# One-pass graph attention on one core: ScalarE takes the multiplication of values by weights for two of a turn's eight pairs

## The chip, the core and the metric

The kernel runs on one core of a Trainium2 chip. The metric is the device time of one execution in microseconds (us); three runs of the kernel before are shown, and one more execution was taken with the hardware profiler. Engines are named as in the profile: PE is TensorE's matmuls, PEld its weight loads, DVE is VectorE, ACT is ScalarE, POOL is GpSimd, SP is SyncE, which issues most transfers.

## The reference

Four graph layers follow each other on 6250 nodes with 256 features and 100000 edges that are sorted by destination; after each the result is added to its input and normalised. Only the third layer is touched here. It is an attention over edges with 8 heads of 32 features:

```python
Q = (x @ Wq).reshape(n, H, D)
K = (x @ Wk).reshape(n, H, D)
V = (x @ Wv).reshape(n, H, D)
scores = jnp.einsum('ehd,ehd->eh', Q[dst], K[src]) * SCALE
attn_max = jnp.zeros((n, H), scores.dtype).at[dst].max(scores)
w = jnp.exp(scores - attn_max[dst])
attn_sum = jnp.zeros((n, H), w.dtype).at[dst].add(w)
w = w / (attn_sum[dst] + 1e-08)
msg = V[src] * w[:, :, None]
out = jnp.zeros((n, H, D), msg.dtype).at[dst].add(msg)
```

The change concerns the line that makes `msg`. The rest of that layer is a product with `Wo`, two normalisations and a feed-forward block.

## The kernel before

The attention stage goes over the edges once. A visit is 128 edges of one tile of 128 destination nodes; 16 visits make a turn, in eight pairs k = 0 to 7, and there are 52 turns. For each edge a row of 512 numbers (key, then value) is gathered from `kv_table` into one of 48 slots in SBUF: three sets of 16, used in rotation, in the tiles that the program calls X and arena. A turn lives through three steps: in step n (the steps are written out by `steps_of`), turn n is gathered and scored ("main"), turn n-1 has its maxima and weights found ("links"), and turn n-2 has its values weighted and summed ("sums"). All engines have one program each, in order, and wait for each other through counting semaphores. What they do in a step:

- POOL (`gathers`, L1319): for each half of the turn three steps ahead in slots, that is, of turn n+1 during step n, it waits until PE has blended that half of turn n-2 (semaphore `blended`), copies eight columns of indices (L1324) and issues eight indirect gathers of 256 KB (L1328).
- SP (`turn_loads`, L1356): for each pair it waits for `pairs_ready`, which PE sets after a lookup, and loads two query tiles of 128 KB (L1365). After the third pair's loads, by its own count, it issues three small tables (`penalties`, L1351 and L1353) and the 512 KB row of node numbers of a later turn (`node_row`, L1344), which waits for ACT's `show`.
- PE: in each pair `lookups` (L1392) spreads the queries of a pair ahead to its edges, `blend` (L1426) sums the weighted values of two visits into PSUM, `chain` (L1402 to L1412) turns scores and spreads maxima.
- ACT: `show` second half (L1455), `hot` (L1469, L1473: one-hot rows of turn n-1 in the slots' key part), `nodes_of` (L1449), `refs` (L1478), `show` first half of the next turn (L1455, L1460), `weights` (L1485 to L1495: the exponentials, written into the last eight columns of each row's key part, and the factor by which the running sum is rescaled).
- DVE (`step`, L1612): `scaled` (L1574, L1576: rescale one tile of the running sum), and then for each pair k: `weigh` (L1592, values times weights of two visits at once, 128x512), `add` of an earlier visit's sum (L1585), `multiply` (L1602, keys times queries, which waits for the gathered half at k = 0 and k = 4), another `add`, `reduce` (L1610), and at k = 1, 2, 3 and 5 a piece of `links_of` (scans, transposes; at k = 5 the subtraction L1561 that lowers the scores).

The order of the pair in DVE's program is this:

```python
for k in range(PAIRS):
    if sums:
        weigh(old, k)
        if k > 0:
            add(old, tile, 2 * k - 2)
    if main:
        multiply(now, k)
    if sums and k > 0:
        add(old, tile, 2 * k - 1)
    if main:
        reduce(now, k)
```

Of the kernel before, what the change touches and what calls it, by code (L numbers as in the profile page):

```python
# [21 lines left out]
ACT = mybir.ActivationFunctionType  # L22
# [8 lines left out]
D = 256  # L31
# [12 lines left out]
HEADS = 8  # L44
# [55 lines left out]
def build_program(nc, a, out, last_stage=99):  # L100
    ctx = ExitStack()
    with ctx:
# [319 lines left out]
        PIECES = 16 * GTURNS + 16  # L422
        QUERY_BASE = 16 * GTURNS + 16
        queries_asked = sem("queries_asked")
        SEG_BASE = 16 * GTURNS + 16
        KV_ROWS = [16 * HALF * len(range(g, TURNS, 3)) for g in range(3)]
        idx_set = sem("idx_set")
# [953 lines left out]
        def attention_tensor(pe):  # L1381

            def lookups(turn_, k):
                n = turn_[1]
                if k % 4 == 0:
                    pe.wait_ge(nodes_shown, at(turn_, 2, k // 4 + 1))
                pe.wait_ge(pair_used, at(turn_, PAIRS, k + 1))
                visits = [n * U + 2 * k + u for u in range(2)]
                for v in visits:
                    pe.wait_ge(q_in[v % QR], turn_[0] * (16 * (3 * U // QR)) + (16 * (v // QR) + 16 + QUERY_BASE))  # L1390
                for u, v in enumerate(visits):
                    m = pe.matmul(bank[1 + (n * PAIRS + k) % 3][:, u * D:(u + 1) * D], nodesT[:, 2 * k + u, :], q_ring[v % QR],  # L1392
                                  start=True, stop=True)
                m.then_inc(pairs_ready, 1)

            def chain(turn_, k):
                n = turn_[1]
                if k == 0:
                    pe.wait_ge(scores_done, at(turn_, PAIRS, PAIRS))
                    pe.wait_ge(fall_kept, at(turn_, 1, 1))  # L1400
                    pe.sem_inc(transposes_asked, 1)
                    pe.matmul(bank[0][:, 0:P], scores_now[n % 3], ident[:, 0:P], start=True, stop=True)  # L1402
                    pe.matmul(bank[0][:, P:2 * P], scores_now[n % 3], anti, start=True, stop=True).then_inc(scores_turned, 1)
                if k == 4:
                    pe.wait_ge(turn_refs, at(turn_, 1, 3 + 1))
                    pe.sem_inc(transposes_asked, 1)
                    pe.matmul(bank[0][:, 2 * P:3 * P], seg_refs, ident[:, 0:P], start=True, stop=True).then_inc(seg_turned, 1)
                if k == 6:
                    pe.wait_ge(refs_kept, at(turn_, 1, 1))
                    pe.wait_ge(last_kept, at(turn_, 1, 1))  # L1410
                    pe.matmul(bank[0][:, 3 * P:3 * P + HEADS], ones[0:1, :], edge_refs[0:1, 0::U], start=True, stop=False)
                    pe.matmul(bank[0][:, 3 * P:3 * P + HEADS], minus_last, last_refs, start=False, stop=True  # L1412
                              ).then_inc(fall_ready, 1)

            def blend(turn_, k):
                n = turn_[1]
                if k == 0:
                    pe.wait_ge(weights_set, at(turn_, 2, 2))
                if k % 4 == 0:
                    pe.wait_ge(hot_built, at(turn_, 2, k // 4 + 1))  # L1420
                pe.wait_ge(weighed, at(turn_, PAIRS, k + 1))
                for u in range(2):
                    v = 2 * k + u
                    pe.wait_ge(blend_added, at(turn_, U, v + 1))
                    row = slots(n, v, 1)[:, 0, :]
                    pe.matmul(bank[4 + v % 4][:, 0:AW], row[:, 0:P], row[:, D - HEADS:2 * D], start=True, stop=True  # L1426
                              ).then_inc(blended, 1)

            def step(now, main, links, sums):
                for k in range(PAIRS):  # L1430
                    if main and k < PAIRS - 1:
                        lookups(now, k + 1)
                    elif main and now[1] < TURNS - 1:
                        lookups(before(now, -1), 0)
                    if sums:
                        blend(before(now, 2), k)
                    if links:
                        chain(before(now, 1), k)

            pe.sem_inc(blended, 3 * U)  # L1440
            pe.sem_inc(pairs_ready, 3)
            lookups((0, 0), 0)
            steps_of(step)

        def attention_scalar(act):
# [34 lines left out]
            def weights(turn_):  # L1480
# [13 lines left out]
                act.wait_ge(sums_scaled, at(turn_, 2, 2))  # L1494
                act.activation(scale_now[n % 3], fall, ACT.Exp, scale=first_now[n % 3]).then_inc(scale_set, 1)  # L1495

            def step(now, main, links, sums):
                if main:
                    show(now, 1)
                if links:  # L1500
                    hot(before(now, 1))
                if main and now[1] < TURNS - 1:
                    nodes_of(before(now, -1))
                if links:
                    refs(before(now, 1))
                if main and now[1] < TURNS - 1:
                    show(before(now, -1), 0)
                if links:
                    weights(before(now, 1))
# [9 lines left out]
        def attention_vector(v, st, regs):  # L1519

            def links_of(turn_, k):
                g = turn_[1] % 3
                fwd_pen, bwd_pen = seg_pen[g][:, 0, :], seg_pen[g][:, 1, :]
                fwd, bwd = bank[0][:, 0:P], bank[0][:, P:2 * P]
                a_f, pen0, a_b, pen1 = (seg_lvl[g][LEVEL, n * U:(n + 1) * U] for n in range(4))

                def two(x):
                    return x.unsqueeze(1).to_broadcast([97, 2, U])

                if k == 1:  # L1530
                    v.wait_ge(scores_turned, at(turn_, 1, 1))
                    v.wait_ge(seg_pen_in[g], turn_[0] * 48 + (SEG_BASE + 48 * (turn_[1] // 3 + 1)))
                    v.tensor_tensor_scan(seg_fwd[:, 0:P], fwd_pen, fwd, -BIG, ALU.add, ALU.max)
                    st.link(v.tensor_tensor_scan(seg_bwd[:, 0:P], bwd_pen, bwd, -BIG, ALU.add, ALU.max))
                    v.transpose(ends_f, seg_fwd[:, P - 1:P + 31])
                    st.link(v.transpose(ends_b, seg_bwd[:, P - 1:P + 31]))
                if k == 2:
                    for n in range(2):
                        cut = slice(n * U, (n + 1) * U)
                        v.tensor_tensor_scan(lev_f[LEVEL, n, 2:U + 2], a_f, ends_f[LEVEL, cut], lev_f[LEVEL, n, 1:2],  # L1540
                                             ALU.add, ALU.max)
                        m = st.mark(v.tensor_tensor_scan(lev_b[LEVEL, n, 0:U][:, ::-1], a_b[:, ::-1], ends_b[LEVEL, cut][:, ::-1],
                                                         -BIG, ALU.add, ALU.max))
                    st.reached(m)
                    v.tensor_tensor(links_f[LEVEL, :].rearrange("p (n v) -> p n v", n=2), lev_f[LEVEL, :, 1:U + 1], two(pen0), ALU.add)
                    st.link(v.tensor_tensor(links_b[LEVEL, :].rearrange("p (n v) -> p n v", n=2), lev_b[LEVEL, :, 1:U + 1], two(pen1),
                                            ALU.add))
                    v.transpose(cols_f, links_f[:, :])
                    v.transpose(cols_b, links_b[:, :])
                    st.link(v.tensor_copy(lev_f[LEVEL, :, 1], lev_f[LEVEL, :, U + 1]))  # L1550
                if k == 3:
                    v.tensor_tensor_scan(seg_fwd[:, 0:P], fwd_pen, fwd, cols_f[:, 0:1], ALU.add, ALU.max)
                    st.link(v.tensor_tensor_scan(seg_bwd[:, 0:P][:, ::-1], bwd_pen, bwd, cols_b[:, 0:1], ALU.add, ALU.max))
                    if turn_[1] > 0:
                        v.wait_ge(seg_turned, at(turn_, 1, 0))
                    v.scalar_tensor_tensor(out=seg_refs, in0=seg_fwd[:, 0:P], scalar=0.0, in1=seg_bwd[:, 0:P], op0=ALU.max,
                                           op1=ALU.max).then_inc(turn_refs, 1)
                if k == 5:
                    v.wait_ge(refs_kept, at(turn_, 1, 1))
                    scores = scores_now[g]  # L1560
                    v.tensor_tensor(scores, scores, edge_refs, ALU.subtract).then_inc(scores_lower, 1)  # L1561
# [50 lines left out]
            def step(now, main, links, sums):  # L1612
# [2 lines left out]
                    tile = scaled(old)  # L1615
                for k in range(PAIRS):
                    if sums:
                        weigh(old, k)
                        if k > 0:
                            add(old, tile, 2 * k - 2)  # L1620
                    if main:
# [841 lines left out]
```

## Time and profile before

| what | us |
|---|---|
| median of three runs | 8110.27 (8105.77 to 8110.56) |
| the profiled execution's own time | 8118.92 |
| its span, first to last instruction | 8117.2 |
| PE / DVE / ACT / POOL busy over the span | 6157.8 / 4622.0 / 2221.0 / 1863.2 |
| first and last `weigh` (L1592) of the attention stage | 4814.2 and 6179.1 |

The attention stage is about a sixth of the span. Times in the rows below are microseconds from the span's start; in a timeline row the second number is the duration, and a bracket gives the idle time of that engine before the row and what ended it. A row of a transfer's issue is marked SPq. The profile infers what ended a wait from semaphore events.

### The profile page before, as it was taken

What the parts mean: (1) busy time and instruction counts of PE and PEld (TensorE: products, weight loads), DVE (VectorE), ACT (ScalarE), POOL (GpSimd) and SP (SyncE); (2) the same over time, 40 slices, a digit from 0 to 9 for tenths busy, and PEclk for the clock granted to TensorE, in tenths of its full rate; (3) what the DMA queues carried; (4) which work ended last, traced back from release to release, by engine and by line L of the source; (5) the groups of instructions that cost most, each with busy time, mean ns of one, the idle gap of its engine ahead of it and who ended that gap; (6) DMA issues with size and microseconds to landing.
All of it is one profiled execution on the core that took longest, in us unless ns stands there. A gap on an engine that the chain in (4) does not pass through costs nothing.

```text
span 8117.2 us, 148281 instructions
## 1 busy us (share of the span) xinstructions
PE 6157.8 (76%) x35779; PEld 4459.2 (55%) x35780; DVE 4622.0 (57%) x12390; ACT 2221.0 (27%) x5372; POOL 1863.2 (23%) x2226
## 2 busy tenths in 40 slices
PE   5466666799986899979999776666666746777776
PEld 4111111487876797858878565555454634444444
DVE  8899999512122212151111659898998565666666
ACT  0266666400000101020000134444442212333333
POOL 0100000000000000000000146656661006777750
PEclk9555555798988898979999989999998877777778
DMA  2244444354978693525555178888883004444431
GB/s 58 72 134 132 132 133 132 137 202 155 337 286 331 279 367 139 202 73 195 202 185 202 64 243 262 263 259 264 260 261 99 0 10 114 127 127 125 127 93 57
DMA packets 675537, 1387.77 MB, mean 171 GB/s; under 512 B 149277, under 2 KB 523085, under 8 KB 623818
## 3 DMA queue, kind: packets, MB, share of 16 engines
q1 hardware_dynamic: 565232, 1053.06, 36.9%
q0 software_dynamic: 107904, 330.32, 13.5%
q10 hardware_dynamic: 2178, 2.08, 0.1%
q14 instruction: 164, 1.34, 0.1%
q8 instruction: 59, 0.97, 0.0%
HBM read 1183.73 MB, written 202.18 MB: 171 GB/s over the span
## 4 chain that ended last, share of the span: by engine, by line
PE 41%; DVE 20%; issue 15%; DMA 10%; DVEq 5%; POOL 5%; ACT 2%; SPq 1%; ACTq 0%; POOLq 0%
PE bank L1049 24%; PE bank L1150 4%; DMA ACC<-joins_d 4%; PE bank L2011 4%; POOL X L1328 2%; DMA X<-kv_table,arena 2%; DVE arena L875 2%; DVE arena L902 2%; DVE ACC L2158 2%; POOL arena L1328 1%; PE bank L1131 1%; DMA arena<-kv_table,arena 1%; DVE arena L648 1%; ACT arena L871 1%; PE bank L1977 1%
## 5 line engine op out<-in xcount | busy, mean ns | idle before, releaser
L1049 PE MATMUL bank<-arena 128*128 128x384 bf16 (+2 forms) x9800 | 1340.7, 297 | 144.4 <-DVE arena L1021 114.4
L1096 DVE TENSOR_REDUCE node_max<-bank 128x128 f32<-128x384 f32 (+2 forms) x392 | 169.6, 433 | 2090.6 <-PE bank L1054 2090.6
L1049 PEld LDWEIGHTS bank<-arena 128*128 128x128 f16 x9800 | 1168.1, 145 | 301.6 <-DVE arena L1021 115.9
L1049 PE MATMUL bank<-arena,ACC 128*128 128x384 bf16 (+2 forms) x9800 | 1054.6, 269 | 99.0 <-DMA ACC<-joins_d 48.5
L856 PE MATMUL bank<-arena 128*128 128x392 f16 x1568 | 776.1, 504 | 387.6 <-DVE arena L875 240.0
L1049 PEld LDWEIGHTS bank<-arena,ACC 128*128 128x128 f16 x9800 | 957.0, 149 | 188.9 <-issue 54.0
L1174 ACT ACTIVATE arena<-bank 128x256 f32<-128x256 f32 (+3 forms) x600 | 202.9, 338 | 2644.5 <-PE bank L1131 2433.9
L1950 POOL DMA_INDIRECT arena<-xp_table,arena x832 | 839.5, 1009 | 264.2 <-issue 254.8
L871 ACT CAST arena<-bank 128x392 f16<-128x392 f32 x1568 | 751.2, 487 | 456.6 <-DVE arena L902 214.4
L1167 POOL COPY arena<-ACC 128x256 f32 (+3 forms) x250 | 80.6, 324 | 3358.6 <-DVE ACC L1100 2766.0
L2011 PE MATMUL bank<-arena 128*128 128x258 f32 x1664 | 665.7, 534 | 224.8 <-DVE ACC L2158 181.3
L856 PEld LDWEIGHTS bank<-arena 128*128 128x128 f16 x1568 | 164.0, 105 | 990.5 <-DVE arena L875 538.3
L2011 PEld LDWEIGHTS bank<-arena 128*128 128x128 f32 x1664 | 378.5, 257 | 396.4 <-issue 244.0
L875 DVE TENSOR_SCALAR arena<-arena,ACC 128x441 f16<-128x441 f16 x1576 | 527.5, 335 | 92.7 <-issue 91.5
L902 DVE TENSOR_TENSOR arena<-arena 128x392 f16<-128x392 f16 x1568 | 565.9, 361 | 7.1
L2158 DVE TENSOR_TENSOR ACC<-ACC,bank 128x258 f32 x832 | 352.5, 424 | 266.1 <-PE bank L2011 158.5
L1328 POOL DMA_INDIRECT arena<-kv_table,arena x424 | 418.8, 988 | 159.7 <-issue 116.5
L1426 PE MATMUL bank<-X 128*128 128x264 f32 x816 | 246.5, 427 | 246.6 <-DVE X L1592 145.3
L1328 POOL DMA_INDIRECT X<-kv_table,arena x408 | 396.0, 970 | 158.3 <-issue 115.9
L1131 PE MATMUL bank<-ident,arena 128*128 128x128 f32 (+2 forms) x950 | 250.8, 327 | 236.5 <-POOL arena L1167 127.9
L1167 POOL COPY arena<-X 128x256 f32 x150 | 60.1, 402 | 1582.7 <-DMA counts_d<-arena 1234.3
L857 PE MATMUL bank<-arena 128*128 128x49 f16 x1568 | 388.2, 248 | 0.0
(423 smaller groups left out, 9238.5 us busy)
## 6 DMA issues: line engine op xcount, KB each, us to landing
arena<-counts_d SPq DMA_DIRECT2D x200, 1568.0 KB, 6.1
ACC<-counts_d SPq DMA_DIRECT2D x200, 1568.0 KB, 7.0
counts_d<-arena SPq DMA_DIRECT2D x1568, 98.0 KB, 1.7
arena<-seqb_d SPq DMA_DIRECT2D x105, 512.0 KB, 6.1
dlast<-q_table SPq DMA_DIRECT2D x278, 128.0 KB
X<-q_table SPq DMA_DIRECT2D x278, 128.0 KB
norm_work<-q_table SPq DMA_DIRECT2D x138, 128.0 KB
ACC<-q_table SPq DMA_DIRECT2D x138, 128.0 KB
```

What stands on the lines that cost most here:

```text
L856: pe.matmul(bank[j % 4][:, 0:EXT], lo_now[:, j, :], hi_now[:, j, 0:EXT], start=True, stop=True)
L857: m = pe.matmul(bank[4 + b][:, 0:TILES], lo_now[:, j, :], hi_now[:, j, EXT:HW_], start=(j == 0), stop=(j == U - 1), skip_group_check=True)
L871: act.copy(staged_c[:, j % NSLOT, :], bank[j % 4][:, 0:EXT]).then_inc(counts_staged, 1)
L875: v.tensor_scalar(hi_now[:, (j + ahead) % U, 0:HW_], iota_hi[:, 0:HW_], hi_tab[:, ds(i * U + (j + ahead), 1)], None, ALU.is_equal).then_in ...
L902: v.tensor_tensor(current[:, j * EXT:(j + 1) * EXT], staged_c[:, j % NSLOT, :], current[:, ds(prev[j] * EXT, EXT)], ALU.add).then_inc(curr ...
L1049: m = pe.matmul(got[:, 0:3 * w], weights[:, s, :], hsplit[:, s * 3 * w:(s + 1) * 3 * w], start=(s == 0), stop=(extra_rows and s == TILES - 1))
L1131: m = pe.transpose(bank[u][0:kw, k * P:(k + 1) * P], pre[:, u, k * kw:(k + 1) * kw], ident[:, 0:P])
L1150: m = pe.matmul(bank[2 + u + 2 * (n // 2)][:, (n % 2) * w_out:(n % 2 + 1) * w_out], turned[0:kw, u, k, :], wt(k), start=(k == 0), stop=(k ...
L1328: nc.gpsimd.indirect_dma_start(slots(n, h * HALF + j, 1)[:, 0, :], None, kv_table, bass.IndirectOffsetOnAxis(idx_ahead[:, lo + j:lo + j + ...
L1950: nc.gpsimd.indirect_dma_start(ring3[:, s, 0:GW], None, xp_table, bass.IndirectOffsetOnAxis(idx48[:, s:s + 1], 0)).then_inc(half_in[2 * c ...
L2011: pe.matmul(bank[4 + k % 4][:, 0:RW], oh16[:, k, :], ring3[:, c * U + k, :], start=True, stop=True).then_inc(product3, 1)
L2158: v.tensor_tensor(acc, acc, bank[4 + k % 4][:, 0:RW], ALU.add).then_inc(added3, 1)
```

## The change

`weigh` of pairs 4 and 6 leaves DVE. A new function of the same name on ACT does it for both visits of those pairs, head by head: 2 x 2 x 8 = 32 instructions a turn, each a Copy of 128x32 with a scale that is read per partition from the weight column, in place, each counting up a new semaphore `act_weighed`. It stands in ACT's step between `show` and `hot`. PE's `blend` waits for `act_weighed` in these pairs, and for `weighed` with the other six counted anew. The subtraction of `links_of` moves from the end of pair 5 to the end of pair 6. No transfer and no matmul is added, removed or moved in its own engine's program.

```diff
+        act_weighed = sem("act_weighed")
+        ACT_PAIRS = (4, 6)
...
-                pe.wait_ge(weighed, at(turn_, PAIRS, k + 1))
+                if k in ACT_PAIRS:
+                    pe.wait_ge(act_weighed, at(turn_, 32, 16 * (ACT_PAIRS.index(k) + 1)))
+                else:
+                    pe.wait_ge(weighed, at(turn_, PAIRS - 2, k + 1 - sum(o < k for o in ACT_PAIRS)))
...
+            def weigh(turn_):
+                act.wait_ge(weights_set, at(turn_, 2, 2))
+                for k in ACT_PAIRS:
+                    for u in range(2):
+                        row = slots(turn_[1], 2 * k + u, 1)[:, 0, :]
+                        for h in range(HEADS):
+                            value = row[:, D + h * HD:D + (h + 1) * HD]
+                            act.activation(value, value, ACT.Copy, scale=row[:, D - HEADS + h:D - HEADS + h + 1]
+                                           ).then_inc(act_weighed, 1)
+
             def step(now, main, links, sums):
                 if main:
                     show(now, 1)
+                if sums:
+                    weigh(before(now, 2))
                 if links:
                     hot(before(now, 1))
...
-                if k == 5:
+                if k == 6:
                     v.wait_ge(refs_kept, at(turn_, 1, 1))
...
-                        weigh(old, k)
+                        if k not in ACT_PAIRS:
+                            weigh(old, k)
```

On ACT, where one step passes to the next in the middle of the stage, the order before is this (L1489 to L1495 are the end of `weights`, L1455 is `show`, L1469 and L1473 are `hot`, L1449 is `nodes_of`, L1478 is `refs`):

```order
L1489 ACTIVATE moments<-bank 128x8
L1491 COPY moments<-moments 128x8
L1495 ACTIVATE node_max<-moments 128x8
L1455 ACTIVATE arena<-arena,ones 128x1024
L1469 ACTIVATE X<-iota,dloc 128x128 x8
L1473 ACTIVATE X<-X,ones 128x8x128
L1469 ACTIVATE X<-iota,dloc 128x128 x8
L1473 ACTIVATE X<-X,ones 128x8x128
L1449 ACTIVATE arena<-arena,small 128x2048
L1478 COPY moments<-bank 128x128
```

and with the change, where L1509 is the new multiplication and the other line numbers are 5 higher than before:

```order
L1494 ACTIVATE moments<-bank 128x8
L1496 COPY moments<-moments 128x8
L1500 ACTIVATE node_max<-moments 128x8
L1460 ACTIVATE arena<-arena,ones 128x1024
L1509 ACTIVATE arena<-arena 128x32 x32
L1474 ACTIVATE X<-iota,dloc 128x128 x8
L1478 ACTIVATE X<-X,ones 128x8x128
L1474 ACTIVATE X<-iota,dloc 128x128 x8
L1478 ACTIVATE X<-X,ones 128x8x128
L1454 ACTIVATE arena<-arena,small 128x2048
L1483 COPY moments<-bank 128x128
```

The 32 instructions stand in front of `hot`, so `hot`, `nodes_of` and `refs` come behind them.

On DVE, from the reduce of pair 5 to the weigh of pair 7, the order before is this (ISA and TENSOR_LOAD rows set up addresses of tiles):

```order
L1610 TENSOR_REDUCE dlast<-arena 128x2x8
L1561 TENSOR_TENSOR dlast<-dlast,moments 128x128
L1592 TENSOR_TENSOR X<-X 128x2x256
L1585 ISA
L1585 TENSOR_TENSOR ACC<-ACC,bank 128x264
L1602 TENSOR_TENSOR arena<-bank,arena 128x2x256
L1585 ISA
L1585 TENSOR_TENSOR ACC<-ACC,bank 128x264
L1610 TENSOR_REDUCE dlast<-arena 128x2x8
L1565 TENSOR_LOAD tile_of
L1566 ISA
L1592 TENSOR_TENSOR X<-X 128x2x256
```

and with the change, 17 lines further down in the file:

```order
L1627 TENSOR_REDUCE dlast<-arena 128x2x8
L1602 ISA
L1602 TENSOR_TENSOR ACC<-ACC,bank 128x264
L1619 TENSOR_TENSOR arena<-bank,arena 128x2x256
L1602 ISA
L1602 TENSOR_TENSOR ACC<-ACC,bank 128x264
L1627 TENSOR_REDUCE dlast<-arena 128x2x8
L1582 TENSOR_LOAD tile_of
L1583 ISA
L1578 TENSOR_TENSOR dlast<-dlast,moments 128x128
L1609 TENSOR_TENSOR X<-X 128x2x256
```

The weigh of pair 6 is gone (that of pair 4 likewise, further up), and the subtraction stands behind the reduce of pair 6 and not behind that of pair 5.

## Rows read from the trace of the kernel before

**Rows 1.** Busy time by stretch: us, busy (instructions) by engine, PEclk, DMA share, GB/s.

```profile
5400.00:5600.00 200.00, 134.88 (x552) 99.22 (x552) 180.68 (x448) 95.68 (x215) 120.88 (x135) 0.96 0.82 265
```

**Rows 2.** Waits, 4700 to 6200: engine, line, releaser, us in total, times, longest.

```profile
ACT moments L1478 <- PE bank L1407: 549.8, 52, 13.0
...
DVE X L1602 <- DMA X<-kv_table,arena: 67.7, 34, 8.4
...
DVE arena L1602 <- DMA arena<-kv_table,arena: 32.2, 18, 3.7
```

**Rows 3.** Timeline, a turn: DVE, POOL, ACT and SP at the points named.

```profile
5404.56 0.69 DVE L1602 TENSOR_TENSOR arena<-bank,arena 128x512 f32<-128x512 f32 x1 [1.51 <-DMA arena<-kv_table,arena]
...
5415.32 0.19 POOL L1324 COPY arena<-idx_tab 128x8 int32 x1 [3.94 <-PE bank L1426]
...
5418.99 0.27 ACT L1478 COPY moments<-bank 128x128 f32<-128x128 f32 x1 [10.35 <-PE bank L1407]
...
5421.76 0.28 DVE L1561 TENSOR_TENSOR dlast<-dlast,moments 128x128 f32<-128x128 f32 x1
...
5422.30 0.90 SPq L1365 DMA_DIRECT2D X<-q_table  x2
...
5424.74 0.30 ACT L1495 ACTIVATE node_max<-moments 128x8 f32<-128x8 f32 x1
...
5424.95 1.13 ACT L1455 ACTIVATE arena<-arena,ones 128x1024 f32<-128x1024 bf16 x1
...
5425.12 0.95 POOL L1328 DMA_INDIRECT X<-kv_table,arena  x1 [0.30 <-issue]
...
5425.99 2.43 ACT L1469 ACTIVATE arena<-iota,dloc 128x128 f32<-128x128 f32 x8
...
5426.25 0.34 SPq L1344 DMA_DIRECT2D arena<-seqb_d  x1
5426.51 0.19 POOL L1324 COPY arena<-idx_tab 128x8 int32 x1 [0.45 <-PE bank L1426]
...
5428.30 0.42 DVE L1574 TENSOR_TENSOR ACC<-ACC,node_max 128x256 f32 x1 [0.33 <-DVE ACC L1585]
...
5431.60 0.69 DVE L1602 TENSOR_TENSOR X<-bank,X 128x512 f32<-128x512 f32 x1 [2.19 <-DMA X<-kv_table,arena]
```

**Rows 4.** Groups by line and form, 4700 to 6200: count, busy us, mean ns, idle before.

```profile
L1592 DVE TENSOR_TENSOR arena<-arena 128x512 f32<-128x512 f32 x212 | 145.5, 687 | 1.9
...
L1473 ACT ACTIVATE arena<-arena,ones 128x1024 f32<-128x1024 f32 x53 | 60.9, 1148 | 1.7
```

**Rows 5.** Timeline of a turn in which POOL pauses behind its first gather.

```profile
4935.70 0.94 POOL L1328 DMA_INDIRECT X<-kv_table,arena  x1 [1.50 <-issue]
...
4943.15 0.34 SPq L1344 DMA_DIRECT2D arena<-seqb_d  x1
...
4943.20 0.95 POOL L1328 DMA_INDIRECT X<-kv_table,arena  x1 [0.30 <-issue]
...
4949.26 0.69 DVE L1602 TENSOR_TENSOR X<-bank,X 128x512 f32<-128x512 f32 x1 [2.60 <-DMA X<-kv_table,arena]
```

**Rows 6.** Timeline, last gather and its multiply: first and last of 47 turns.

```profile
4865.10 0.95 POOL L1328 DMA_INDIRECT X<-kv_table,arena  x1 [0.30 <-issue]
...
4869.97 0.69 DVE L1602 TENSOR_TENSOR X<-bank,X 128x512 f32<-128x512 f32 x1 [0.58 <-DMA X<-kv_table,arena]
...
6091.36 0.94 POOL L1328 DMA_INDIRECT X<-kv_table,arena  x1 [0.30 <-issue]
...
6097.49 0.69 DVE L1602 TENSOR_TENSOR X<-bank,X 128x512 f32<-128x512 f32 x1 [1.82 <-DMA X<-kv_table,arena]
```

**Rows 7.** The same pair in the last of the nine turns with POOL's pause.

```profile
6011.69 0.94 POOL L1328 DMA_INDIRECT X<-kv_table,arena  x1 [0.30 <-issue]
...
6018.20 0.69 DVE L1602 TENSOR_TENSOR X<-bank,X 128x512 f32<-128x512 f32 x1 [3.41 <-DMA X<-kv_table,arena]
```

**Rows 8.** Instructions on the gathered table: count, duration ns min/median/max, first and last start.

```profile
L1328 POOL DMA_INDIRECT X<-kv_table,arena x408: 941/946/1477, 4782.8 to 6091.4; - x136
```

## The prediction

> **What bounds the kernel now.** Only the attention stage is touched, so I read that stage. First the busy time by stretch [rows 1]: in 200 us in the middle of it VectorE works 180.68 us, 90%, and ScalarE 95.68 us, 48%. That looks like a stage bound by VectorE, with ScalarE to spare, and 90% is the trap. Second the waits [rows 2]: VectorE waits 34 + 18 = 52 times, once in each of the 52 turns, 67.7 + 32.2 = 99.9 us in all, and always for the gather, in front of a multiply L1602. Third the timeline, which shows what this wait is part of [rows 3]. The multiply of pair 0 starts at 5404.56. VectorE then runs without a gap through pairs 0 to 3, PE blends pair 3, and only then does POOL, idle for 3.94 us, begin the next turn's first half with its copy at 5415.32: 10.76 us. It issues eight gathers, the last at 5425.12: 9.80 us. That one lands in time for the next multiply of pair 0 at 5431.60: 6.48 us. The sum, 27.04 us, is the turn, and it closes on itself. I formed these three pieces for the 47 turns from 4869.97 to 6097.49 (the ends are [rows 6]). The first is 10.75 to 10.78 us in 42 of them and 11.06 at most. The second is 9.8, or 11.0 in the nine turns in which POOL pauses behind its first gather for 1.50 us and not 0.30 [rows 5, 7]. The third is 4.57 to 7.31, mean 5.87. The mean turn is 26.66 us. **So the loop that sets the time is blend of pair 3, gather of a half, pairs 0 to 3, blend of pair 3. VectorE's pairs 4 to 7 are not in it;** they run while the gather is under way, and at their end VectorE waits 1.8 us on average.
>
> **The change part by part.** *VectorE.* It takes out two of the eight weigh instructions per turn, 2 x 0.687 = 1.37 us [rows 4], 104 in all. Both stood in pairs 4 and 6, outside the loop. What hides them is the gather. Without them VectorE comes to the multiply of pair 0 1.37 us earlier and waits about 3.1 us where it waited 1.8. Credit in the loop: nothing. The second half's gather gains little as well: POOL is only 0.45 us from being ready for it when pair 7 is blended [rows 3].
>
> *ScalarE.* No row shows a 128x32 Copy, so I bound it. One instruction over 1024 elements takes 1.148 us [rows 4], and the same 1024 elements in eight take 2.43 us L1469 in [rows 3], so a further instruction costs (2.43 - 1.148) / 7 = 0.183 us. The 32 new ones cover 1024 elements as well: 1.148 + 31 x 0.183 = 6.8 us per turn. The upper end is the pace of the 128-element ones, 32 x 2.43 / 8 = 9.7 us. I take 6.8, since the elements are a quarter. They go in front of the one-hot rows, which have a whole turn until PE reads them, and the time comes out of the 10.35 us for which ScalarE waits in front of L1478 [rows 3], 549.8 / 52 = 10.6 on average [rows 2]. At 6.8 some 3 us of that wait are left; at 9.7 it is just used up. Nobody waits for pair 4's values either: they are ready 3.4 us after ScalarE's show ends at 5426.08, and PE wants them half a turn later. Cost: nothing.
>
> *The subtraction.* It goes from 5421.76 to about 5423.0 (one reduce, a multiply and two adds later, two weighs earlier). Behind it hangs the scale factor, ready at 5425.04, which VectorE reads at 5428.30 [rows 3]. Even if all 1.3 us are passed on, 5426.3 stands against a read at about 5427.1. Nothing.
>
> *The transfers: the one place with a price.* What is late next is the landing, and it depends on what else moves then. Pairs 4 to 7 go faster, so PE's lookups, and SP's loads that wait for them, come earlier against gathers that keep their times. The loads are 128 KB query tiles, the tables and the 512 KB row L1344. SP runs without a pause from 5422.30 to 5426.25 [rows 3], started by the lookup of pair 7, behind one removed weigh less the path through PE: 0.65 us earlier. ScalarE's show, for which L1344 waits too, comes out 0.65 earlier as well. The last query loads in that stretch come behind both removed weighs, up to 1.1 us. Mean: 0.73 us.
>
> What that costs the trace has tried out. In the nine turns with POOL's pause the last seven gathers come 1.2 us late, while SP's loads keep their time: L1344 is issued level with the last gather (4943.15 and 4943.20, [rows 5]), where normally it comes 1.13 to 1.3 us after it (5426.25 and 5425.12, [rows 3]). From the last gather to the multiply these nine take 6.45 us on average (6.06 and 6.51 at their ends, [rows 5, 7]), the other 38 take 5.73 (4.87 and 6.13 at their ends, [rows 6]). So 1.22 us of lead cost 0.72 us, with a standard error near 0.18. For 0.73 us I take 0.72 x 0.73 / 1.22 = 0.43 us per turn. The bounds are nothing (the pause itself could be the cause, or scatter) and the whole 0.72. It counts for turns 3 to 51, whose gathers run beside a shortened second half: 49 x 0.43 = **+21 us**, between 0 and 35.
>
> *The end of the stage.* After the last gather nothing of the loop is left, and VectorE and PE take turns. Three second halves lose 1.37 us each, but the scores, weights and ScalarE's multiplications of the last turn follow each other there: -4.1 to +3. I take one of the three, -1.4 us.
>
> **Sum.** The profiled execution took 8118.92, 8.65 us above the median. 8118.92 + 21 - 1.4 = 8138.5 on its terms, and **8130 us** against the median of 8110.27, +0.24%. About 0.2%, 16 us, is what a measurement of this kernel can tell from no change.
>
> **Rivals.**
>
> *A: the landing doesn't care.* Then all is hidden and only the stage's end moves: 8110 - 1.4 = 8109. For it: the landing scatters by 0.68 us from turn to turn among the 38 alone, without a change in SP's order. Against it: nine against 38 differ by four standard errors. Chance 0.30.
>
> *B: the forecast*, 7 to 35 us more. Chance 0.55. It passes 16 us when the landing loses (16 + 1.4) / 49 = 0.36 us per turn, which I give 0.35 of the 0.55.
>
> *C: POOL issues its gathers faster* once VectorE runs fewer instructions with two inputs in SBUF. The gathers of the first half are issued from 5416 to 5426, beside both removed instructions. If each had held POOL for its 0.687 us, the loop would lose 1.37 us a turn: 8110 - 49 x 1.37 - 1.4 = 8042. It decides as soon as single gathers are longer beside such an instruction. Against it: their durations are 941 ns at least and 946 at the median [rows 8], and the last of a first half takes 0.95 us [rows 3] with VectorE at work beside it. Chance 0.07. The Trainium skill, GPSIMD Engine Reference, section 1 (Specifications), is where this rival comes from: it says that GpSimd's ways into SBUF are shared with VectorE, with contention from VectorE's instructions that have two SBUF inputs. By that rule 8042 would be right; the trace doesn't agree for the issue of these gathers.
>
> *D: ScalarE becomes the late one.* It decides from about 0.31 us per instruction (6.8 + 3 = 9.8 us); beyond that L1478 comes late, VectorE's subtraction, now near 5423.0 against the end of L1478 at 5419.26 [rows 3], still forgives 3.8 us, and then every turn pays. At 0.45 us each, 14.4 us: 14.4 - 9.8 - 3.8 = 0.8 us a turn, 8110 + 39 = 8149. Against it: even the upper row price is 0.304. Chance 0.08. The Trainium skill, ScalarE: Activation LUTs, section Rules for kernel authors, speaks against the change in that it sends multiplications to VectorE and not to ScalarE; here 6.8 us against 1.37 agree that it is the dearer place, but not that it costs the kernel anything.
>
> **How the numbers follow.** Slower by over 0.2%: 0.35 of B and D, 0.43. Within 0.2%: A and the rest of B, 0.50. Faster: C, 0.07. The range goes from A with the most that the end can give and the spread of the runs, 8110 - 4 - 5, a little lowered to 8098, to B's 35 us with the same spread, 8152. Outside lie C and the upper part of D.
>
> **What would show it.** The turn, from multiply to multiply of pair 0, should be 26.7 + 0.4 us, with its first piece still 10.76 and its second 9.8 or 11.0; VectorE's wait for the gather about 3.5 us per turn and not 1.8; ScalarE's 32 instructions near 6.8 us and its wait in front of L1478's counterpart down to about 3; L1344's counterpart 0.5 us behind the last gather and not 1.2. I would be wrong if the first piece got shorter, which I can't see a way to, or if the last piece stayed at 5.9 or fell. One thing could add to it: PE is idle for longer in front of the landing, and the granted clock, 0.96 on average now [rows 1], could be at its lower level more often when pair 3 is blended.

## The result and the profile after

| | before | after |
|---|---|---|
| median of six runs, us | 8110.42 (8105.77 to 8135.01) | 8166.13 (8159.79 to 8176.56) |
| ratio of the times, 95% interval | | 1.0064 (1.0053 to 1.0074) |
| first and last `weigh` on VectorE | 4814.2, 6179.1 | 4812.4, 6228.5 |

The change makes the kernel slower by 0.64%, 52 us by the ratio, with an interval of 43 to 60 (the two medians differ by 55.7). The attention stage, from its first to its last `weigh`, takes 1416.1 us and not 1364.9: 51 us longer, so the loss lies there. The forecast was 8130 us, the range ended at 8152. So the sign was right and the size less than half.

The page of the kernel after begins like this (busy us by engine over the span):

```profile
span 8162.4 us, 149841 instructions
PE 6210.8 (76%) x35779; PEld 4494.6 (55%) x35780; DVE 4556.5 (56%) x12286; ACT 2565.0 (31%) x7036; POOL 1866.7 (23%) x2226
```

VectorE does 66 us less than before, ScalarE 344 us more. In the middle of the stage the stretch that was read in [rows 1] now shows (us, then busy time and instructions of PE, PEld, DVE, ACT and POOL, PEclk, DMA share, GB/s):

```profile
5400.00:5600.00 200.00, 136.21 (x529) 99.74 (x530) 166.38 (x414) 139.77 (x436) 116.29 (x130) 0.93 0.78 253
```

VectorE is at 83% and not at 90%, ScalarE at 70% and not at 48%, and no engine is full. The waits of [rows 2] have become these (us in total, times, longest):

```profile
ACT moments L1483 <- PE bank L1409: 221.1, 52, 8.7
...
DVE X L1619 <- DMA X<-kv_table,arena: 140.1, 34, 7.7
...
DVE arena L1619 <- DMA arena<-kv_table,arena: 70.3, 18, 5.7
```

VectorE waits for the gather 140.1 + 70.3 = 210.4 us where it waited 99.9. It gave 104 x 0.687 = 71 us of work away, and waits 110 us more.

The timeline of a turn is to be read beside [rows 3] (L1619 is the multiply, L1609 the weigh, L1326 POOL's copy, L1330 its gather, L1346 the load that was L1344):

```profile
5426.36 0.69 DVE L1619 TENSOR_TENSOR arena<-bank,arena 128x512 f32<-128x512 f32 x1 [3.52 <-DMA arena<-kv_table,arena]
...
5437.11 0.19 POOL L1326 COPY arena<-idx_tab 128x8 int32 x1 [5.35 <-PE bank L1431]
5438.13 0.97 POOL L1330 DMA_INDIRECT X<-kv_table,arena  x1 [0.83 <-POOL arena L1326]
5439.41 0.95 POOL L1330 DMA_INDIRECT X<-kv_table,arena  x1 [0.30 <-issue]
...
5440.48 0.68 DVE L1609 TENSOR_TENSOR X<-X 128x512 f32<-128x512 f32 x1
...
5440.66 1.32 POOL L1330 DMA_INDIRECT X<-kv_table,arena  x1 [0.30 <-issue]
5442.29 0.95 POOL L1330 DMA_INDIRECT X<-kv_table,arena  x1 [0.30 <-issue]
...
5443.29 0.68 DVE L1619 TENSOR_TENSOR arena<-bank,arena 128x512 f32<-128x512 f32 x1
...
5443.54 0.95 POOL L1330 DMA_INDIRECT X<-kv_table,arena  x1 [0.30 <-issue]
...
5447.00 6.87 ACT L1509 ACTIVATE arena<-arena 128x32 f32<-128x32 f32 x32
...
5447.27 0.34 SPq L1346 DMA_DIRECT2D arena<-seqb_d  x1
5447.29 0.94 POOL L1330 DMA_INDIRECT X<-kv_table,arena  x1 [0.30 <-PE bank L1431]
...
5453.52 0.69 DVE L1619 TENSOR_TENSOR X<-bank,X 128x512 f32<-128x512 f32 x1 [3.45 <-DMA X<-kv_table,arena]
```

The first piece, from 5426.36 to 5437.11, is 10.75 us, as before. The second, to the last gather at 5447.29, is 10.18 and was 9.80. Its eight gathers are as before but for the third, which starts 0.18 us behind the start of a weigh (that of pair 5) and takes 1.32 us where the others take 0.95. The third piece, the landing, is 6.23 here; and L1346 is issued level with the last gather, where it came 1.13 us behind it. All turns are formed in this way for the table below.

### The profile page after: what moved, and what is told of

Read it like the earlier page. It is cut to its first block, busy times and chain, and to the rows that moved or that the text cites. A ratio compares the mean times of both kernels' runs of the same rounds, so it can differ in the third digit from the quotient of the medians.

```text
span 8162.4 us, 149841 instructions
## 1 busy us (share of the span) xinstructions
PE 6210.8 (76%) x35779; PEld 4494.6 (55%) x35780; DVE 4556.5 (56%) x12286; ACT 2565.0 (31%) x7036; POOL 1866.7 (23%) x2226
## 4 chain that ended last, share of the span: by engine, by line
PE 41%; DVE 20%; issue 15%; DMA 11%; DVEq 5%; POOL 5%; ACT 2%; SPq 0%; ACTq 0%; POOLq 0%
PE bank L1051 24%; PE bank L1152 4%; DMA ACC<-joins_d 4%; PE bank L2029 4%; POOL X L1330 3%; DMA X<-kv_table,arena 3%; DVE arena L877 2%; DVE arena L904 2%; DMA arena<-joins_d 2%; DVE ACC L2176 1%; POOL arena L1330 1%; DMA arena<-kv_table,arena 1%; PE bank L1133 1%; ACT arena L873 1%; PE bank L1995 1%
## 5 line engine op out<-in xcount | busy, mean ns | idle before, releaser
L1431 PE MATMUL bank<-X 128*128 128x264 f32 x816 | 268.1, 457 | 261.0 <-DVE X L1609 259.8
L1330 POOL DMA_INDIRECT arena<-kv_table,arena x424 | 414.6, 978 | 159.6 <-issue 111.6
L1330 POOL DMA_INDIRECT X<-kv_table,arena x408 | 400.8, 982 | 158.3 <-issue 106.4
```

What stands on the lines that cost most here:

```text
L1330: nc.gpsimd.indirect_dma_start(slots(n, h * HALF + j, 1)[:, 0, :], None, kv_table, bass.IndirectOffsetOnAxis(idx_ahead[:, lo + j:lo + j + ...
```

## The experiments

Every kernel was cut into the same three pieces, 45 to 48 turns each (e8, whose first piece differs, is told apart). The second piece and the landing are means over the 36 to 39 turns without POOL's pause behind its first gather; in the nine paused turns the second piece is about 1.2 longer in every kernel. The first piece is 10.75 to 10.81 throughout. "Load behind" is the time from the last gather to the issue of the 512 KB load. The ratios are taken against the kernel before as it ran beside each kernel, so they are not the quotients of the medians in this table.

| kernel | turn, all | second piece | landing | load behind | median, us | ratio to before (95%) |
|---|---|---|---|---|---|---|
| before | 26.66 | 9.79 | 5.72 | 1.22 | 8110.42 | |
| after | 27.76 | 10.18 | 6.42 | 0.04 | 8166.13 | 1.0064 (1.0053 to 1.0074) |
| e1, VectorE's half alone | 27.80 | 10.19 | 6.53 | 0.04 | 8163.10 | 1.0065 (1.0049 to 1.0082) |
| e2, ScalarE's half alone | 26.62 | 9.79 | 5.68 | 1.16 | 8117.51 | 1.0006 (0.9996 to 1.0016) |
| e3, pairs 4 and 5 | 27.30 | 9.81 | 6.29 | 0.37 | 8138.62 | 1.0036 (1.0021 to 1.0050) |
| e4, pairs 5 and 7 | 27.75 | 10.12 | 6.38 | 0.68 | 8158.42 | 1.0067 (1.0050 to 1.0084) |
| e12, gathers shifted | 27.75 | 10.19 | 6.48 | 0.02 | 8160.96 | 1.0062 (1.0045 to 1.0079) |
| e5, change, load late | 26.23 | 10.18 | 4.93 | 2.34 | 8085.03 | 0.9968 (0.9955 to 0.9980) |
| e9, before, load late | 25.53 | 9.80 | 4.72 | 3.52 | 8066.79 | 0.9947 (0.9930 to 0.9963) |
| e6, subtraction back | 28.23 | 10.15 | 6.89 | -0.15 | 8184.87 | 1.0089 (1.0064 to 1.0114) |

### Which half of the change costs: e1 and e2

e1 keeps the change but for ScalarE's work and PE's wait for it:

```diff
-                if k in ACT_PAIRS:
-                    pe.wait_ge(act_weighed, at(turn_, 32, 16 * (ACT_PAIRS.index(k) + 1)))
-                else:
+                if k not in ACT_PAIRS:
...
-                if sums:
-                    weigh(before(now, 2))
```

> VectorE's half of the change alone: pairs 4 and 6 are weighed by nobody, so their values go unweighted into the sums; ScalarE has no new instructions. Theory (the 49 turns pay for what a shorter second half does: one gather of the first half starts just behind a weigh and takes 1.3 us and not 0.95, and SP's loads come some 1.2 us earlier against the last gather): turn 27.75 us, second piece 10.2, landing 6.5, 8155 to 8175 us, ratio near 1.006. Rival (ScalarE's 32 instructions disturb the gathers or the transfers): turn 26.7, 8110, ratio 1.000.

e2 is the kernel before, with all eight weighs on VectorE in the old order and the subtraction and PE's waits as they were; it adds ScalarE's 32 instructions in place with a scale of one, and VectorE waits for them (shown here against the change):

```diff
-                            act.activation(value, value, ACT.Copy, scale=row[:, D - HEADS + h:D - HEADS + h + 1]
+                            act.activation(value, value, ACT.Copy, scale=ones[:, h:h + 1]
...
-                        if k not in ACT_PAIRS:
-                            weigh(old, k)
+                        if k in ACT_PAIRS:
+                            v.wait_ge(act_weighed, at(old, 32, 16 * (ACT_PAIRS.index(k) + 1)))
+                        weigh(old, k)
```

> ScalarE's half alone on the kernel before: the 32 instructions run as in the change, but multiply by one, and VectorE weighs all eight pairs as before. Theory: nothing, turn 26.7, second piece 9.8, landing 5.9, 8110 us, ratio 0.999 to 1.001. Rival (ScalarE disturbs): turn up to 27.75, up to 8165.

e1 has the whole loss, 1.0065, with the same pieces as the change. e2 has none, with the pieces of before. ScalarE's 32 instructions are free (e2), and so is PE's wait for them, since e1 without either is as slow as the change. What is left is VectorE's program: two weighs fewer and the subtraction one pair later. e6 below puts the subtraction back, and the loss stays.

### Which gather is hit: e3, e4 and e12

Of the gathers that start 0.02 to 0.5 us behind the start of a weigh, 53 of 59 took over 1.03 us before and 65 of 66 after; of the others it was 2 of 692 and 0 of 654 (all gathers of 47 and 45 turns). The kernel before had them too. Here is one of before, in a second half, VectorE and POOL:

```profile
5428.72 0.69 DVE L1592 TENSOR_TENSOR X<-X 128x512 f32<-128x512 f32 x1
...
5428.81 1.42 POOL L1328 DMA_INDIRECT X<-kv_table,arena  x1 [0.30 <-issue]
```

It starts 0.09 us behind the weigh and ends 1.51 behind that start; the one of the change above started 0.18 behind and ended 1.50 behind. The gather's 0.95 us seem to begin only some 0.55 us into the weigh, whenever POOL arrives before that. One that is under way when the weigh starts is not longer (e3's row at 5432.10 below). Nor is it any VectorE instruction that does this. The multiply is as long as the weigh, but takes one of its inputs from PSUM: the fifth gather of the change starts 0.25 us behind one (5443.54 against 5443.29) and takes 0.95. Over the 47 middle turns of all fourteen profiles, 1291 gathers start 0.02 to 0.5 us behind a multiply and the longest takes 0.96 us; 965 start so behind a weigh, and 913 of them take over 1.03. What counts is therefore where gathers fall against weighs. Before, none of the first half fell so. After, the third did in 36 of 46 turns and the second in 8 (counted above 1.2 us). In the nine paused turns it is the second gather, which POOL's pause puts where the third is otherwise. To test this the pairs were chosen so that no gather, or another one, falls behind a weigh:

```diff
-        ACT_PAIRS = (4, 6)
+        ACT_PAIRS = (4, 5)
```

> The change with pairs 4 and 5 on ScalarE and not 4 and 6. If a gather is lengthened exactly when it starts within 0.55 us behind the start of a weigh, then here none of the first half is: weighs stand at about 5.2 and 7.9 us behind POOL's copy, gathers start at 4.8, 6.05, 7.3 and 8.55. So second piece 9.8 us in ordinary turns, landing near 6.4 since SP's loads still lead, turn 27.3, 8110 + 30 = 8140 us. Rival (fewer weighs make gathers longer in any place, or the longer gather has another cause): second piece 10.2 as in the change, 8160 and more.

and the same with (5, 7):

> The change with pairs 5 and 7 on ScalarE. By the same rule the fifth gather of the first half, at 6.05 us behind the copy, meets the weigh of pair 6, which stands at about 5.85: it should take about 1.3 us and the third 0.95 again, second piece 10.1 to 10.2, landing near 6.4, 8150 to 8165 us. Rival (the third gather is long for a cause of its own, such as POOL's count): the third stays long, the fifth not.

In e3 the weighs of the half and the gathers beside them, in order of time, are these:

```profile
5432.10 0.95 POOL L1330 DMA_INDIRECT X<-kv_table,arena  x1 [0.30 <-issue]
...
5432.54 0.68 DVE L1609 TENSOR_TENSOR X<-X 128x512 f32<-128x512 f32 x1
...
5433.35 0.95 POOL L1330 DMA_INDIRECT X<-kv_table,arena  x1 [0.30 <-issue]
...
5435.21 0.69 DVE L1609 TENSOR_TENSOR X<-X 128x512 f32<-128x512 f32 x1
...
5435.85 0.94 POOL L1330 DMA_INDIRECT X<-kv_table,arena  x1 [0.30 <-issue]
```

The first of these gathers starts 0.44 us ahead of a weigh, the others 0.81 and 0.64 behind one. None is longer, and the second piece is 9.81. In e4 the third gather is untouched and the fifth starts 0.20 us behind the weigh of pair 6:

```profile
5388.54 0.68 DVE L1609 TENSOR_TENSOR arena<-arena 128x512 f32<-128x512 f32 x1
...
5388.74 1.30 POOL L1330 DMA_INDIRECT X<-kv_table,arena  x1 [0.30 <-issue]
```

It is long in 33 of 46 turns, the fourth in 7, and the second piece is 10.12. All three kernels take two weighs out of the second half of VectorE's pairs.

e12 moves the gathers of the change against the same weighs, by a second copy of the indices ahead of them:

```diff
+                    pool.tensor_copy(arena[:, 16056:16064].bitcast(I32), idx_tab[:, ds(at(turn_, U, h * HALF), HALF)]).then_inc(idx_copied, 1)
-                    pool.wait_ge(idx_copied, at(turn_, 2, h + 1))
+                    pool.wait_ge(idx_copied, at(turn_, 4, 2 * h + 2))
```

> The change, with one more copy of eight index columns on POOL in front of each half's gathers, which shifts the gathers by about 0.2 us against VectorE. Rule (a gather that starts within 0.55 us behind the start of a weigh waits for that weigh): the third gather still ends when the weigh lets go, so it takes 1.1 and not 1.33 us, and the second piece stays near 10.2 although a copy was added; turn and time as the change, 8160 to 8175 us. Rival (the third gather is long by itself): it stays at 1.33, second piece 10.4, 8175 to 8180.

```profile
5389.73 0.19 POOL L1326 COPY arena<-idx_tab 128x8 int32 x1 [5.25 <-PE bank L1432]
5389.86 0.18 POOL L1327 COPY arena<-idx_tab 128x8 int32 x1
5390.98 0.97 POOL L1331 DMA_INDIRECT X<-kv_table,arena  x1 [0.94 <-POOL arena L1327]
...
5393.10 0.68 DVE L1610 TENSOR_TENSOR arena<-arena 128x512 f32<-128x512 f32 x1
5393.50 1.08 POOL L1331 DMA_INDIRECT X<-kv_table,arena  x1 [0.30 <-issue]
```

The first gather comes 1.25 us behind the copy and not 1.02, so the third starts 0.40 behind the weigh and not 0.18, and takes 1.08 and not 1.32: it still ends 1.48 behind the weigh's start. What the gathers lose at the front they win back at the weigh, and the second piece stays at 10.19. So the added copy was free here, since the weigh is what the gathers wait for.

### What the landing pays: e5, e9 and e6

e5 is the change, e9 the kernel before, each with the 512 KB load two pairs later in SP's program:

```diff
-                        if not last:
-                            node_row(before(turn_, -1))
+                    if k == 4 and not last:
+                        node_row(before(turn_, -1))
```

> The change, with the 512 KB load of node numbers issued by SP two pairs later in its program (with the fifth pair's loads, not the third's), so that it comes behind the first half's landing. Theory (this load and what follows it, sharing the transfer engines with the last gathers, makes the landing later): landing from 6.6 down to 5.9 or less, second piece unchanged at 10.2 with its long third gather, turn 27.1 or less, 8165 - 49 x 0.7 = 8130 us or less. Rival (the landing is later for another reason, such as the second half's gathers): 8165 as in the change.

> The kernel before, with only the 512 KB load of node numbers two pairs later in SP's program. Theory (that load shares the transfer engines with the last gathers): landing from 5.9 down to about 5.1, as in the change with the same edit, pieces one and two as before (10.76 and 9.8), turn 25.9, 8112 - 49 x 0.75 = 8075 us. Rival (it helps only where a gather was made late): 8112.

The last gather, the multiply that it lets go and the load, in a turn of e9:

```profile
5374.62 0.94 POOL L1328 DMA_INDIRECT arena<-kv_table,arena  x1 [0.30 <-issue]
...
5378.17 0.34 SPq L1344 DMA_DIRECT2D arena<-seqb_d  x1
...
5379.28 0.69 DVE L1602 TENSOR_TENSOR arena<-bank,arena 128x512 f32<-128x512 f32 x1 [0.35 <-DMA arena<-kv_table,arena]
```

With the load 3.55 us behind the last gather the landing is 4.66 us, and VectorE waits 0.35. On average the landing falls from 5.72 to 4.72 in e9 and from 6.42 to 4.93 in e5, whose second piece stays at 10.18. The same three rows of a turn of e5:

```profile
5382.32 0.95 POOL L1330 DMA_INDIRECT arena<-kv_table,arena  x1 [0.30 <-PE bank L1431]
...
5384.61 0.34 SPq L1346 DMA_DIRECT2D arena<-seqb_d  x1
...
5386.98 0.69 DVE L1619 TENSOR_TENSOR arena<-bank,arena 128x512 f32<-128x512 f32 x1 [1.90 <-DMA arena<-kv_table,arena]
```

With the load later in both, the change's landing is 0.21 longer than that of before, where it was 0.70 longer: most of that loss goes with this load's place. The query loads that stood behind it in SP's program come earlier by the edit, so what they add or spare isn't told apart. Both kernels become faster than the kernel before. e9 is a version that beats both by one moved line.

e6 puts the subtraction back to the end of pair 5 in the change (`if k == 5`), the one edit that e1 left in place:

> The change, with VectorE's subtraction left behind pair 5 as before. Theory: it stands behind the weigh that the third gather meets, so the third gather stays long and the lead of the loads stays: turn 27.7, 8160 to 8170 us. Rival (the move of the subtraction is the culprit): 8110 to 8120.

ScalarE's `show` and with it the load come earlier still, 0.15 us ahead of the last gather. The forecast, 8160 to 8170, was missed. By the medians, 8184.87 against 8166.13, the subtraction's move helps, but the two intervals overlap, so this isn't shown. But the landing, 6.89, is more than the load's lead gives (below).

### In the loop: e8, e7, e10 and e11

If pairs 4 to 7 aren't in the loop, weighs of pairs 0 to 3 are. All four kernels have the subtraction at pair 5. e8 takes pairs 1 and 2:

```diff
-        ACT_PAIRS = (4, 6)
+        ACT_PAIRS = (1, 2)
...
-                if k == 6:
+                if k == 5:
```

> The change with pairs 1 and 2 on ScalarE and the subtraction behind pair 5. Theory: both removed weighs are in the loop and everything behind pair 3's blend keeps its order and phase against the gathers, so first piece 10.76 - 1.2 to 1.4 = 9.4 to 9.6 us, second 9.8 with no long gather in the first half, landing 5.9 as before, turn 25.4, 8110 - 49 x 1.3 = 8046 us. Rival: like the change, 8165.

This was a miss: 8129.14 us, a ratio of 1.0024 (1.0015 to 1.0034). The first piece is 10.23 on average (9.65 to 9.67 in 12 of 47 turns, 10.62 to 10.64 in 19, in between in most of the others), the second 9.98, and the landing 6.21 with the load 0.71 behind: 0.53 won and 0.19 + 0.49 lost. The second piece is longer because the gathers have shifted here too: the first is over 1.03 us in 30 of 47 turns and the fifth in 23. PE's timeline, with VectorE's weigh of pair 3 between, and then the stretches up to it (columns as in [rows 1]):

```profile
5305.97 1.20 PE L1431 MATMUL bank<-arena 128*128 128x264 f32 x4
...
5311.32 0.69 DVE L1609 TENSOR_TENSOR arena<-arena 128x512 f32<-128x512 f32 x1
...
5312.06 2.13 PE L1431 MATMUL bank<-arena 128*128 128x264 f32 x4 [4.03 <-DVE arena L1609]
```

```profile
5306.00:5308.00 2.00, 2.00 (x9) 1.22 (x7) 1.95 (x7) 2.00 (x5) 1.39 (x3) 1.00 1.00 361
5308.00:5310.00 2.00, 0.04 (x1) 0.00 (x0) 1.88 (x4) 1.97 (x6) 0.55 (x1) 1.00 1.01 349
5310.00:5312.00 2.00, 0.00 (x0) 0.00 (x0) 1.90 (x12) 2.00 (x2) 0.00 (x0) 0.87 0.78 270
5312.00:5314.00 2.00, 1.94 (x5) 1.53 (x6) 2.00 (x6) 0.44 (x1) 0.00 (x0) 0.50 0.02 7
```

PE has blended pairs 1 and 2 early and then has nothing to do for 4.03 us. When the blend of pair 3 comes, which lets POOL go, the granted clock is 0.50, the lower of the two levels, and the blend takes 2.13 us where one takes 1.20 at 5305.97, at 1.00. In such turns nearly all of the loop's gain of 1.1 us (10.76 to 9.65) is given back just where it should have arrived. Not every such wait ends so: in some turns the blend of pair 3 runs at 1.00 after a wait as long, takes 1.16 us, and the first piece is 9.65.

e7 takes pairs 1 and 3, so that the blend that lets POOL go no longer waits for VectorE (`ACT_PAIRS = (1, 3)`); e10 is e7 with the late load of e5:

> The change with pairs 1 and 3 on ScalarE and the subtraction behind pair 5. Theory (pairs 0 to 3 are in the loop, and blend of pair 3 starts the gather): now the first piece gets shorter, by both weighs and by what stands between the landing and pair 3's blend, from 10.76 to some 8 us; then VectorE's own 23.5 us of work per turn is the next limit: turn 24 to 25, 8110 - 49 x 2.2 = 8000 us, between 7980 and 8045. Rival (VectorE's share alone counts, whichever pair): like the change, 8165; rival (ScalarE too late for pair 1): 8110 and more.

> Pairs 1 and 3 on ScalarE, subtraction behind pair 5, and the load of node numbers two pairs later. Theory: with pairs 1 and 3 VectorE is busy for 94% and waits for a gather in half of the turns only, so an earlier landing has little left to give: 7975 to 7997 us. Rival (the landing still sets each turn): 7997 - 49 x 0.8 = 7958 or less.

e11 takes pairs 1, 3 and 5 with the late load (`ACT_PAIRS = (1, 3, 5)`, 48 counts a turn):

> Pairs 1, 3 and 5 on ScalarE with the later load. Theory: VectorE's work was the limit with two pairs, so one weigh less gives up to 0.69 us per turn, 7940 to 7975 us, unless ScalarE (some 23 of 23.5 us per turn) becomes the limit. Rival (ScalarE late): 7990 to 8040.

e7 takes 7996.59 us, 0.9860 (0.9843 to 0.9876); e10 7997.54, 0.9864 (0.9847 to 0.9880); e11 7994.30, 0.9855 (0.9839 to 0.9872). They beat both kernels by 113 us and more, and can't be told from each other. The stretch of [rows 1] in e7, and its waits for the gather:

```profile
5400.00:5600.00 200.00, 151.69 (x606) 116.38 (x605) 189.34 (x470) 160.12 (x512) 133.48 (x149) 0.92 0.89 287
```

```profile
DVE X L1619 <- DMA X<-kv_table,arena: 23.9, 14, 7.6
...
DVE arena L1619 <- DMA arena<-kv_table,arena: 10.9, 14, 2.8
```

and the same stretch in e11:

```profile
5400.00:5600.00 200.00, 147.84 (x608) 114.48 (x608) 184.40 (x460) 184.22 (x630) 130.23 (x148) 0.93 0.88 286
```

In e7 the first piece is 8.65 us on average and the turn 24.33. VectorE is at 95% and waits for the gather 28 times, 34.8 us in all, and in front of pair 0 in only 13 of the 52 turns: in the others the gather's loop no longer sets the time, VectorE does. So moving the load from 2.85 to 5.19 us behind the last gather (e10) brings nothing. e11 was a miss: 7940 to 7975 was expected of one more weigh less on VectorE, and the time is that of e10. VectorE and ScalarE are both at 92% there; which of the waits between them sets the turn isn't shown.

## Why the prediction was wrong, point by point

**The loop was right.** Pairs 4 to 7 are outside it: the first piece stayed at 10.76, VectorE's 71 us bought no time, and its wait for the gather took their place (1.9 us per turn before, 4.0 after; 3.5 was forecast). e7 shows the same from the other side: the same two instructions' worth, taken inside the loop, is worth 114 us.

**ScalarE was right.** The 32 instructions take 6.87 us, against 6.8 worked out. Its wait in front of L1483 is 221.1 / 52 = 4.25 us, against 3 forecast, and the turn is 1.1 longer. e2 shows that they cost nothing. Rival D falls; so does A, since the landing does care. The stage's end was put at -1.4 us; from the last turn's multiply of pair 0 to the last `weigh` it is 53.1 us where it was 55.9, so -2.8, inside the bounds given.

**The step that failed: "against gathers that keep their times".** The prediction moved VectorE and SP against the gathers and left the gathers where they were, a term put at nothing. One gather of the first half now falls behind a weigh and is 0.37 us longer, nearly every turn. This is in the loop: 10.18 - 9.79 = 0.39 us.

**Rival C was put aside by a wrong reading.** It named the mechanism, with a gain: fewer such weighs, faster gathers. It was dismissed by the minimum and median of [rows 8], 941 and 946 ns, and by one gather. The same row has the maximum, 1477: single gathers *were* longer, which was the point from which C was to decide. A median shows nothing of a delay that hits 55 of 751. The gathers of the first half stood clear of the weighs, so nothing was to be gained; removing two weighs moved the others against them. The Trainium skill, GPSIMD Engine Reference, section 1 (Specifications), which says that GpSimd's ways into SBUF are contended by VectorE's instructions with two SBUF inputs, is borne out: 1.32 to 1.42 us against 0.95, where the prediction had said that the trace disagrees. In these rows it is a matter of the start alone, so it is no price per instruction, as rival C had it, but one of phase.

**The landing: right in its rate, wrong in its lead.** Forecast were 0.73 us of lead at 0.72 / 1.22 = 0.59 us each, 0.43 us. Measured is 6.42 - 5.72 = 0.70, and the lead is 1.22 - 0.04 = 1.18: 0.59 x 1.18 = 0.70. Of the lead, 0.78 us are the load coming earlier behind POOL's copy (11.01 to 10.23), about the 0.73 of the forecast. The other 0.39 are the last gather coming later: the failed step enters here a second time. Had the gathers kept their times, 0.59 x 0.78 = 0.46 would have been the whole cost. e3, where they do, has 0.85 of lead, loses 0.57 in the landing and 29 us in time, inside the forecast's 7 to 35.

**The sum.** 0.39 + 0.70 = 1.09 us a turn, 49 times: 53 us, and -2.8 at the end: 51 us, against 51 measured over the stage. The forecast was 0.43 a turn. Of the 0.66 missing, 0.39 is the gather itself and 0.59 x 0.39 = 0.23 its share in the landing.

**The clock** was named as something that could add to it. It didn't: the first piece, which holds the blend of pair 3, is unchanged. It did in e8.

**Left open.** The rate of 0.59 fits after, e1, e2 and e3 to 0.11 us. Of e4 (0.54 of lead, 0.66 of landing) and e6 (1.37 and 1.17) it explains 0.32 and 0.81, some 0.35 us less than each lost, and in e9 it would give 4.36 where 4.72 was measured. So the load's lead isn't all that the landing depends on; other transfers of the stretch weren't moved by themselves. In 6 of the 38 unpaused turns of e9 VectorE, and not the landing, was the last to be ready, so its 4.72 is a little more than the landing alone. POOL's pause comes in every fifth turn of every kernel, with nothing in the records to explain it.

## What to carry to other kernels

Before taking work off a busy engine, form the loop that closes on itself and ask whether the instruction is in it: the same two multiplications cost 52 us outside it and, with pairs 1 and 3, gained 114 in it. Being in it is not enough: pairs 1 and 2 lost 0.24%. Work that is taken away also shifts all that follows it, so look in the trace for what depends on phase (a maximum far above the median is its mark) and for transfers whose order against the critical one turns round. A large load that is needed only later belongs behind the transfer that everybody waits for: one moved line was worth 0.53% in the kernel as it was.

## What was not expected of the hardware

- An indirect gather on POOL that starts less than some 0.5 us behind the start of a 0.69 us VectorE multiplication with both inputs in SBUF ends about 1.5 us behind that start (1.51, 1.50, 1.50, 1.48 in the four rows shown), and so takes 1.08 to 1.42 us in these rows instead of 0.95. One that starts before the multiplication, or 0.64 behind its start, takes 0.95. One that starts 0.02 to 0.5 us behind a multiplication of the same length with one input in PSUM isn't longer either (1291 gathers, none over 0.96 us).
- A 512 KB load that is issued level with the last of eight 256 KB gathers, and not 2.3 us behind it, makes the gathered half usable 1.5 us later (6.42 against 4.93).
- After 4.03 us without work PE ran a blend at a granted clock of 0.50: 2.13 us and not 1.20 (e8, in part of its turns).
- ScalarE's 32 instructions of 128x32 follow each other every 0.21 us, 6.87 us together.
